# One spreading product per pair from parity-split rows, the first convolution moved ahead of the later normalisation, and new engine orders

**Profile.** One profiled execution on the slowest core, in us unless ns is written; L12 is line 12 of the kernel. 1 busy time (PEld: TensorE's weight loads), 2 busy tenths in 40 slices (PEclk: granted clock), 3 DMA queues, 4 the chain that ended last, 5 costly groups with the idle time before them and its releaser, 6 DMA issues.

```text
span 125.3 us, 2680 instructions; the slowest of 8 cores (124.2 to 125.3 us)
## 1 busy us (share of the span) xinstructions
PE 113.5 (91%) x839; PEld 103.3 (82%) x839; DVE 92.4 (74%) x235; ACT 91.8 (73%) x303; POOL 81.3 (65%) x136
## 2 busy tenths in 40 slices
PE   5578999999879799999996999999999999999970
PEld 5347956675668589999996999999999999999970
DVE  3584499988189999999998998999896643132372
ACT  2586799975999899999999572664625758727931
POOL 5029609998899959999999499997892001840000
PEclk9999999999999999999999999999999999999999
DMA  2680178700398999702800000000000000000020
GB/s 81 117 163 2 36 177 257 227 32 8 101 300 228 311 211 331 199 0 59 276 8 0 3 0 0 5 0 0 0 5 0 0 0 0 8 0 5 0 63 21
DMA packets 6686, 10.13 MB, mean 81 GB/s; under 512 B 1560, under 2 KB 3216, under 8 KB 6672
## 3 DMA queue, kind: packets, MB, share of 16 engines
q1 hardware_dynamic: 6252, 9.83, 28.4%
q10 hardware_dynamic: 420, 0.14, 0.4%
HBM read 9.67 MB, written 0.29 MB: 80 GB/s over the span
## 4 chain that ended last, share of the span: by engine, by line
PE 76%; DVE 11%; issue 4%; DMA 3%; POOL 2%; ACT 1%; SPq 1%; DVEq 0%
PE opsum L955 20%; PE hpsum L938 20%; PE ypsum L873 8%; DVE hst L1133 5%; PE vb L849 4%; DMA xs<-in_L_attn_x 3%; PE vb L839 3%; PE ypsum L955 3%; PE vb L938 3%; PE vb L729 2%; DVE vb L1108 2%; PE work L787 2%; PE work L897 1%; POOL pring L507 1%; PE opsum L795 1%
## 5 line engine op out<-in xcount | busy, mean ns | idle before, releaser
L507 POOL TENSOR_TENSOR pring<-hst,cb 128x512 f32<-128x512 f32 x32 | 40.5, 1276 | 5.3 <-DMA cb<-c_dram 4.2
L1133 DVE TENSOR_TENSOR_SCAN hst<-decays,vb 128x512 f32<-128x512 f32 x32 | 38.3, 1211 | 0.1
L671 ACT ACTIVATE hb<-hpsum,late_cols 128x128 f32<-128x128 f32 x112 | 32.0, 372 | 6.9 <-PE hpsum L938 6.2
L955 PE MATMUL opsum<-w,hb 128*128 128x128 f32 x224 | 30.6, 276 | 1.0 <-DVE acc L1188 1.0
L938 PE MATMUL hpsum<-xft,w 128*128 128x128 f32 x224 | 30.2, 276 | 0.0
L955 PEld LDWEIGHTS opsum<-w,hb 128*128 128x128 f32 x224 | 27.6, 192 | 1.2 <-DVE acc L1188 1.2
L938 PEld LDWEIGHTS hpsum<-xft,w 128*128 128x128 f32 x224 | 27.6, 192 | 0.1
L623 ACT ACTIVATE decays<-delta,Amat 128x127 f32<-128x127 f32 x64 | 19.2, 387 | 0.0
L1188 DVE SCALAR_TENSOR_TENSOR acc<-opsum,wr,acc 128x128 f32<-128x128 f32 x28 | 9.6, 344 | 10.8 <-PE opsum L955 8.5
L1108 DVE TENSOR_TENSOR vb<-du,vb 128x512 f32<-128x512 f32 x25 | 16.4, 682 | 0.7 <-PE vb L849 0.7
L873 PE MATMUL ypsum<-ident,pring 128*128 128x128 f32 x104 | 15.2, 274 | 0.6 <-POOL pring L507 0.6
(11 more groups left out here) (147 smaller groups left out, 166.5 us busy)
## 6 DMA issues: line engine op xcount, KB each, us to landing
cb<-c_dram SPq DMA_DIRECT2D x6, 512.0 KB, 6.8
w<-in_L_ffn_W SPq DMA_DIRECT2D x2, 1024.0 KB, 10.4
cb<-c_dram SPq DMA_DIRECT2D x4, 256.0 KB, 6.6
conv_raw<-in_L_attn_conv_w SPq DMA_DIRECT2D x1, 512.0 KB, 4.9
out_x<-xo SPq DMA_DIRECT2D x4, 64.0 KB, 1.5
xs<-in_L_attn_x SPq DMA_DIRECT2D x1, 192.0 KB, 3.9
win<-in_L_attn_W_in ACTq DMA_DIRECT2D x1, 128.0 KB, 2.7
wz<-in_L_attn_W_in SPq DMA_DIRECT2D x1, 128.0 KB, 5.3
```

The lines of the kernel that those rows point to most:

```text
L507: pool.tensor_tensor(pring[:, i % RP, :, :, :], hst[:, 2 * p:2 * p + 2, :, :], cb[:, c % CBUF, 2 * p:2 * p + 2, :].unsqueeze(2).broadcast_ ...
L671: last = act.activation(hb[:, i % HID, f, :], hidden_bank(c, e)[:, f * P:(f + 1) * P], ACT.Relu, bias=late_cols[:, B1C + u:B1C + u + 1])
L955: last = pe.matmul(bank[:, 0:D], hb[:, i % HID, f, :], w2[:, e, f, :], start=(f == 0), stop=(f == FC - 1), skip_group_check=True)
L1133: dve.tensor_tensor_scan(hst[:, 2 * p:2 * p + 2, :, :].rearrange("p s h t -> p (s h t)"), decays[:, slot(c), 2 * p:2 * p + 2, :, :].rearra ...
```

**Timings so far.**

- time, median of 3 runs: 127.41 us (127.29 to 143.49)
- profiled execution, its own time: 127.36 us
- its span on core 0, the slowest: 125.3 us (cores 124.2 to 125.3)
- busy TensorE / VectorE / ScalarE / GpSimd: 113.5 / 92.4 / 91.8 / 81.3 us
- chain of waits, share of TensorE / VectorE: 76% / 11%
- spreading products (L849), 128x256, x50: 11.6 us busy
- granted TensorE clock, mean of core 0: 1.000

**Computes.**

```python
x = x + layernorm(attn(layernorm(x)))        # attn: _mamba(layernorm(x)*g + b) + x
x = x + layernorm(ffn(layernorm(x)))
# _mamba: 256 channels d, 16 states n
xi, z = split(xn @ W_in)
xc = silu(causal_conv4(xi) + conv_b)
dt_lo, B, C = split(xc @ W_xp, [8, 24])      # 8 + 16 + 16 columns
delta = softplus(dt_lo @ W_dt + dt_bias)
h_t[d,n] = h_{t-1}[d,n]*exp(delta_t[d]*A[d,n]) + delta_t[d]*xc_t[d]*B_t[n]
y_t[d] = sum_n h_t[d,n]*C_t[n] + xc_t[d]*D_skip[d]
out = (y*silu(z)) @ W_out
# ffn: softmax over the two best of 8 router logits;
# sum_e w_e * (relu(x @ W1[e] + b1[e]) @ W2[e] + b2[e]), hidden width 512
```

**Change tried.** For a unit that VectorE drives, the two products, one for each state, each writing 128 tokens twice (once for each half of the channels), become one. `xd` now holds each row twice: copy 0 with the odd rows zeroed, copy 1 with the even rows zeroed. `pick` has a column for each pair with ones at both rows, so that one product gives state 2p in its first 128 columns and state 2p+1 in the next. It fills the second half of the bank, and VectorE's drive reads it with the half of the channels as a broadcast dimension. The split of the projection has two more VectorE passes to make the copies.

At the start the first convolution stands ahead of `normalize(1)`, the later transposes behind the first `x_dbl`; ScalarE's silu comes before its `turn(1)`, with the softplus table load between. Warm-up products are half as wide, in the same numbers (four at the start, three ahead of `x_dbl`, two behind the first step). `KEEP` (idle products that fill a gap) is 6 instead of 5. The reciprocal deviation used by `experts_input` goes to a PSUM column. All four order tables are new.

```diff
-WARM = [4, 3, 0, 2]
+WARM = [4, 0, 0, 0, 3, 0, 2, 0]
+RS_COL = 384
-KEEP = 5
+KEEP = 6
 TENSOR = {
-    'conv_in': [3, 6, 7, 12],
-    'gate_in': [17, 20],
-    'x_dbl': [19],
-    'time_steps': [21],
-    'turn_later': [28],
+    'conv_in': [4, 5, 8, 9],
+    'gate_in': [1, 17],
+    'x_dbl': [16],
+    'time_steps': [19],
+    'turn_later': [22],
...
 SCALAR = {
-    'silu': [16, 17],
-    'gate_silu': [18, 19],
-    'step_size': [20, 21],
+    'silu': [12, 13],
+    'gate_silu': [14, 15],
+    'step_size': [16, 17],
...
 VECTOR = {
-    'split_xdbl': [22],
-    'copy_later': [25],
+    'split_xdbl': [18],
+    'copy_later': [21],
...
-        pick = sb("pick", [XR, NST], F32R)
+        pick = sb("pick", [XR, NP], F32R)
+        parity = sb("parity", [P, 2])
-        xd = sb("xd", [XR, T], F32R)
+        xd = sb("xd", [XR, 2, T], F32R)
...
             def first_step_size():
-                act.preload_act_table_set(SOFTPLUS_TABLES)
...
-                inverse_deviation(rsc[:, c, 1:2], mvc[:, c, 1, 1:2], rsc_ready, 4 * c + 2)
+                inverse_deviation(rsc[:, c, 1:2], mvc[:, c, 1, 1:2], rsc_ready, 4 * c + 2, into=work[:, RS_COL:RS_COL + 1])
...
             act.preload_act_table_set(SILU_TABLES)
+            silu_first()
+            act.preload_act_table_set(SOFTPLUS_TABLES)
             turn(1)
-            silu_first()
             first_step_size()
...
-                    pe.matmul(bank[:, 0:P], ident[:, :], ident[:, :], start=True, stop=True)
+                    pe.matmul(bank[:, 0:P // 2], ident[:, :], ident[:, 0:P // 2], start=True, stop=True)
...
-                    for s in range(2):
-                        n = 2 * p + s
-                        last = pe.matmul(vb[i % VB][:, s, :, :], pick[:, n:n + 1].broadcast_to([XR, P]),
-                                         xd[:, span(c)].unsqueeze(1).broadcast_to([XR, NH, P]), start=True, stop=True)
-                    last.then_inc(b_filled, 1)
+                    pe.matmul(vb_flat[i % VB][:, DI:2 * DI], pick[:, p:p + 1].broadcast_to([XR, P]), xd[:, :, span(c)],
+                              start=True, stop=True).then_inc(b_filled, 1)
...
+            warm_up(vb_flat[0], WARM[1])
             turn(0)
+            warm_up(vb_flat[0], WARM[2])
             in_first()
-            turn(1)
+            warm_up(vb_flat[0], WARM[3])
             pe.wait_ge(late_loaded, 3 * 16)
             pe.transpose(vb_flat[1][:, 0:NLATE], late_rows[:, :], ident[0:NLATE, 0:NLATE]).then_inc(late_turned, 1)
-            warm_up(vb_flat[0], WARM[1])
+            warm_up(vb_flat[0], WARM[4])
             x_dbl(0)
-            warm_up(vb_flat[0], WARM[2])
+            turn(1)
+            warm_up(vb_flat[0], WARM[5])
             first_step()
-            warm_up(vb_flat[2], WARM[3])
+            warm_up(vb_flat[2], WARM[6])
...
-                dve.tensor_copy(xd[:, group(g)], work[0:XR, 0:n]).then_inc(xd_high, 1)
-                dve.wait_ge(xd_high, g + 1)
-                dve.tensor_tensor(xd[LOW_ROW:XR, group(g)], work[LOW_ROW:XR, 0:n],
-                                  xd[LOW_ROW:XR, group(g)].bitcast(F32), ALU.subtract).then_inc(xd_ready, 1)
+                dve.wait_ge(parity_made, 1)
+                for s in range(2):
+                    dve.tensor_scalar(xd[:, s, group(g)], work[0:XR, 0:n], parity[:, s:s + 1], None, ALU.mult).then_inc(xd_high, 1)
+                for s in range(2):
+                    dve.wait_ge(xd_high, 2 * g + s + 1)
+                    low = xd[LOW_ROW:XR, s, group(g)]
+                    last = dve.scalar_tensor_tensor(out=low, in0=work[LOW_ROW:XR, 0:n], scalar=parity[LOW_ROW:XR, s:s + 1],
+                                                    in1=low.bitcast(F32), op0=ALU.mult, op1=ALU.subtract)
+                last.then_inc(xd_ready, 1)
...
-                dve.tensor_tensor(v, du[:, :, span(c)].unsqueeze(1).broadcast_to([P, 2, NH, P]), v, ALU.mult).then_inc(drive_done, 1)
+                spread = vb_flat[i % VB][:, DI:2 * DI].rearrange("p (s t) -> p s t", s=2)
+                dve.tensor_tensor(v, du[:, :, span(c)].unsqueeze(1).broadcast_to([P, 2, NH, P]),
+                                  spread.unsqueeze(2).broadcast_to([P, 2, NH, P]), ALU.mult).then_inc(drive_done, 1)
...
             stats(0)
             normalize(0)
             dve.wait_ge(consts, 3)
-            dve.tensor_copy(pick[:, :], pick0[:, :]).then_inc(pick_made, 1)
+            pairs = pick0[:, :].rearrange("k (p s) -> k p s", s=2)
+            dve.tensor_tensor(pick[:, :], pairs[:, :, 0], pairs[:, :, 1], ALU.add).then_inc(pick_made, 1)
+            dve.tensor_reduce(parity[:, :], ident[:, :].rearrange("p (k s) -> p s k", s=2), AX.X, ALU.add).then_inc(parity_made, 1)
             stats(1)
+            conv_first()
             normalize(1)
-            conv_first()
             copy_late()
```

More of the change, by code:

```diff
@@ L29 @@
 TENSOR = {
-    'fill_drive': [0, 1, 2, 5, 9, 10, 14, 15, 22, 30, 33, 36, 37, 48, 50, 51, 58, 59, 71, 73, 74, 88, 91, 99, 111,
-                   114, 122, 128, 134, 148, 151, 156],
-    'conv_in': [3, 6, 7, 12],
-    'gate_in': [17, 20],
-    'x_dbl': [19],
-    'time_steps': [21],
-    'turn_later': [28],
[L37 to L46, removed]
[6 rows of a table removed]
+    'fill_drive': [0, 2, 3, 6, 7, 12, 13, 18, 21, 28, 29, 35, 39, 40, 41, 56, 60, 61, 64, 76, 77, 95, 96, 100, 110,
+                   116, 125, 130, 140, 143, 158, 161],
+    'conv_in': [4, 5, 8, 9],
[3 more added lines that the diff above has]
+    'turn_later': [22],
+    'keep': [24, 26, 27, 32, 33, 42, 43, 44, 45, 48, 49, 50],
+    'skip': [10, 37, 90, 141],
+    'sum_states': [11, 14, 15, 20, 23, 25, 30, 31, 38, 55, 57, 62, 72, 73, 78, 80, 91, 94, 97, 103, 111, 118, 129,
+                   131, 142, 153, 160, 172, 173, 175, 183, 184],
+    'turn_y': [34, 83, 135, 187],
+    'project_out': [36, 86, 138, 190],
+    'turn_f': [46, 101, 150, 199],
+    'router': [47, 105, 155, 202],
+    'turn_weights': [63, 121, 174, 214],
+    'output_biases': [67, 126, 177, 218],
[6 rows of a table added]
                239, 240],
@@ L55 @@
 SCALAR = {
-    'decay': [0, 1, 2, 3, 4, 5, 6, 7, 8, 9, 10, 11, 12, 13, 14, 15, 23, 24, 25, 27, 28, 29, 30, 32, 33, 34, 36, 37,
-              39, 40, 41, 42, 43, 45, 51, 54, 56, 60, 63, 64, 68, 69, 70, 72, 79, 81, 82, 85, 87, 88, 89, 90, 93, 95,
-              99, 101, 102, 109, 112, 116, 118, 130, 133, 156],
-    'silu': [16, 17],
-    'gate_silu': [18, 19],
-    'step_size': [20, 21],
-    'first_decay': [22, 44, 80],
-    'turn_y': [26, 67, 104, 131],
-    'deviation_out': [31, 71, 107, 135],
@@ L65 @@
[L65 to L72, removed]
@@ L73 @@
-    'deviation_o': [149, 150, 159, 168],
+    'decay': [0, 1, 2, 3, 4, 5, 6, 7, 8, 9, 10, 11, 18, 19, 21, 22, 23, 24, 25, 26, 27, 28, 29, 30, 33, 34, 35, 36,
+              38, 39, 41, 42, 44, 45, 49, 50, 51, 58, 59, 64, 65, 67, 68, 69, 76, 79, 80, 87, 89, 95, 96, 97, 104,
+              115, 116, 122, 126, 127, 129, 135, 138, 142, 167, 168],
+    'silu': [12, 13],
+    'gate_silu': [14, 15],
+    'step_size': [16, 17],
+    'first_decay': [20, 32, 72],
+    'turn_y': [31, 66, 99, 130],
+    'deviation_out': [37, 70, 102, 134],
@@ new lines @@
+    'deviation_in': [40, 75, 106, 136],
+    'turn_f': [43, 78, 108, 140],
+    'route_exps': [48, 83, 113, 145],
+    'turn_weights': [53, 90, 120, 152],
+    'begin_sum': [57, 93, 123, 154],
+    'relu': [46, 47, 52, 54, 55, 56, 60, 61, 62, 63, 71, 73, 74, 77, 81, 82, 84, 85, 86, 88, 91, 92, 94, 98, 100,
+             101, 103, 105, 107, 109, 110, 111, 112, 114, 117, 118, 119, 121, 124, 125, 128, 131, 132, 133, 137, 139,
+             141, 144, 147, 148, 149, 150, 151, 153, 155, 156, 157, 158, 159, 161, 162, 163, 164, 165],
@@ L74 @@
+    'deviation_o': [143, 146, 160, 166],
 }
 VECTOR = {
-    'split_xdbl': [22],
-    'copy_later': [25],
[L78 to L93, removed]
+    'split_xdbl': [18],
@@ new lines @@
+    'copy_later': [21],
+    'drive': [0, 2, 6, 8, 9, 14, 19, 20, 23, 24, 25, 34, 37, 38, 39, 53, 56, 57, 58, 66, 67, 79, 84, 85, 91, 95, 99,
+              104, 109, 113, 122, 128],
+    'add_carry': [1, 4, 7, 10, 11, 16, 22, 27, 29, 31, 32, 40, 44, 45, 47, 54, 59, 61, 65, 68, 74, 81, 86, 87, 94,
+                  98, 105, 110, 116, 117, 125, 130],
+    'scan': [3, 5, 12, 13, 15, 17, 26, 28, 30, 35, 36, 42, 48, 50, 51, 55, 60, 63, 71, 72, 76, 82, 90, 96, 97, 101,
+             106, 115, 119, 127, 129, 132],
@@ L94 @@
+    'gate': [33, 69, 102, 135],
+    'residual': [41, 73, 108, 137],
+    'add_input': [43, 77, 111, 139],
+    'experts_input': [46, 80, 114, 140],
+    'top_two': [49, 88, 120, 145],
+    'softmax': [52, 93, 126, 147],
+    'add_expert': [62, 64, 70, 75, 78, 83, 89, 92, 100, 103, 107, 112, 118, 121, 124, 131, 133, 134, 136, 138, 141,
+                   142, 146, 148, 150, 151, 152, 153, 154, 157, 158, 159],
+    'output_stats': [123, 144, 149, 160],
+    'output': [143, 155, 156, 161],
 }
 GPSIMD = {
```

(26 more changed lines are left out.)

**Forecast.** The prediction took TensorE to bound the kernel from about 44 us on, and the first chunk's start-up chain before that. Sum: 127.4 - 1.9 - 1.0 + 0.2 = 124.7 us; predicted 124.6 us, range 123.1 to 126.6.

**After the run.** The edit cost 10.4% of the run time.

The kernel after took 140.7 us (median of 4 executions, 140.35 to 140.85). The ratio to the kernel before, over its executions near 127.3 us, is 1.104, with a 95% interval of 1.101 to 1.108: slower by 10%. All four executions had four cores at a granted TensorE clock of about 0.83, while two of the four executions of the kernel before, at 143.3 and 143.5 us, are left out of the comparison, so that the ratio sets a lowered clock beside a full one.

What follows compares the result with a forecast made beforehand.

Steps and rivals of the forecast that it cites:

- One product instead of two, 1.9 us off a stretch bound by TensorE: Chunks 2 and 3: 16 pairs each save one spreading product of 0.12 us, 1.9 us; nine earlier pairs count nothing.
- The start, 1.0 us for the convolution ahead of the later normalisation: First chunk's start-up chain: convolution no longer waits for later normalisation, transposes and warm-ups; 1.0 of 3.1 us recovered.
- The added passes and the idle product, 0.2 us: Projection splits: two more VectorE passes each, plus one more idle product, mostly under other waits; cost 0.2 us.
- The new orders, taken at nothing: The new order tables for the engines: counted as no gain and no loss.
- The rival, that VectorE paces, new orders open waits on TensorE and the freed time becomes idle at 127.9 us,: Scans: VectorE paces, drives stay 512 wide, freed time idles, added passes paid in full, 127.9 us; no separate chance given.

**Why the prediction was wrong.**

**The main cause of the measured 140.7 us is the granted clock of TensorE: where the clock is kept, the same instructions take 125.5 us.** On four of eight cores it fell from 1.00 to 0.81 at 20 to 24 us and stayed there but for a stretch at 1.2 GHz; those cores took 138.4 to 139.0 us, the other four 122.4 to 123.5 us. Unchanged, the kernel after took 125.5 us in six later executions on one chip and 125.8 us in six on another, with no core at 0.81. The kernel before shows a step of the same size: on three chips it took 127.7 to 127.9 us (medians) where the clock was kept, and 141.7 to 143.8 us in the 12 of 40 executions in which a pair of cores fell.

What the experiments did not settle is why all four first executions of the kernel after had the fall. Its odds are not those of the chip alone. On the two chips on which both kernels ran side by side, the kernel before fell in 10 of 28 executions and the kernel after in none of 12. The four kernels with the new orders (the kernel after, and it with the old start, with wide warm-ups or with two products) fell together in none of 38 later executions, and the two kernels with the old orders but the one product in, in 2 of 13. So in the later sets the new orders show the fall less often, and in the first set they had it each time, on two pairs of cores each, with the kernel before at 143 us in two of four. That the change raises the odds on some chips or at some moments and lowers them on others is not ruled out. Which chip the first set ran on is not recorded.

**The step that failed** is the one that the sum never wrote down: it took every duration at the clock of the profile of before (1.000) and carried it to all eight cores. The times of before had a warning in them, 143.49 us beside 127.29 and 127.41, and the forecast gave that no chance. What the runs showed in its place is a clock of 0.81 on two pairs of cores and 15 us more. A range of 123.1 to 126.6 us had no place for an execution with two cores at 0.81.

**One product instead of two, 1.9 us off a stretch bound by TensorE: right in size with the new orders, and wrong in its ground.** Putting the second product and the short split back into the kernel after raised it from 125.77 to 127.69 us, 1.92 us. The price of 0.12 us each, times 16 pairs, held. It is what one more product adds in the chain; the mean duration of one in the page before, 334 ns, would have said nearly three times as much. But the one product alone, on the old orders, made the kernel slower, 128.8 against 127.9 us, and cores that kept the full clock lost as well, 125.4 against 125.0 us. The ground given was that TensorE bounds the kernel from 44 us on, read from windows at 50 to 60 and 92 to 104 us. Between 60 and 70 us on core 0 of the kernel before it was busy for only 9.01 of 10 us, and with the one product alone for 8.88, while ScalarE was busy for 9.71 and 9.94. With the new orders it was busy for 10.00 of 10 there. So with the old orders the products saved in the middle became idle time: from VectorE's first accumulation of an expert's output to its ninth it took 22.69 us before, and 22.66 with the one product, which left out nine products between them. Which wait holds the old order there was not tested.

**The start, 1.0 us for the convolution ahead of the later normalisation: too large with the new orders.** With the old start order in the kernel after the time was 126.15 us, ratio 0.987 (0.984 to 0.991), against 0.982 and 0.984 for the kernel after on other chips: 0.4 to 0.7 us, though the intervals overlap. The cores at full clock took 124.1 against 123.5 us. In the trace the step-size products of the first chunk begin 0.4 us earlier. The time that the normalisation gave up was taken by the convolution, and the transposes went ahead of the step-size products.

**The added passes and the idle product, 0.2 us.** The four passes of the later split last 0.57 us each, 1.2 us more in all. With the new orders the one product and its passes together brought 1.92 us, as much as was reckoned for the product alone, so the passes seem to cost next to nothing there; on the old orders they are 1.2 of the 1.4 us by which the scan behind them began later. The idle product was not tested by itself.

**The new orders, taken at nothing: too small, and not a term of its own.** The kernel after with the old orders took 127.04 us (median of the three executions with every core at 0.98 or more; a fourth, with one core at 0.96, took 129.55), and with the new ones 125.5 to 125.8: about 1.3 to 1.5 us across chips on which the kernel before agreed within 0.2 us. On the very chip of the 127.04 us, the kernel after with wider warm-ups, a difference that was worth nothing elsewhere (125.60 against 125.54), took 125.63. But with two products left in, the new orders and the new start together brought nothing: 127.69 us, ratio 1.000 (0.998 to 1.002). The parts do not add up one by one. The new start and narrow warm-ups, too, were worth 1.7 us on the old orders with the one product (128.78 against 127.04) and about 0.5 on the new.

**The sum.** Where the clock was kept, 127.9 us became 125.5 and 127.7 became 125.8, 1.6 to 1.8% faster. The forecast of 124.6 us (its terms add up to 124.7) was 0.9 to 1.2 us too low for those executions, and 16 us too low for those that were measured first. That it came near to the others is in part luck: the product's 1.9 us needed orders that were counted at nothing.

**The rival, that VectorE paces, new orders open waits on TensorE and the freed time becomes idle at 127.9 us,** did not come about with the new orders: on a core of the kernel after that kept the clock VectorE was busy 9.69 of 10 us from 50 to 60 us, but TensorE still 10.00 of 10, and the 1.9 us were gained. Its picture of freed time that becomes idle fits the one product on the old orders, at 128.8 us, where ScalarE was busier than VectorE between 60 and 70 us (9.94 against 9.41 us).

**What to carry to other kernels.**

Look at span and granted clock of every core before explaining a difference; two groups of cores with one program, 123 and 139 us, are no matter of instruction order. When one kernel's executions all have a lowered clock and the other's only in part, run the unchanged kernel again, on more than one chip, before taking the change apart: here two different edits, the old start order and wider warm-ups, seemed to cure a fall that the unchanged kernel did not show in twelve later executions. Price the removal of a product by what it adds to the chain, 0.12 us here, and look for windows in which the engine is idle, over the whole stretch and not in two places: there the saving is lost. And put each part of a change in alone as well as taking it out: here neither half gained anything by itself, and both together gained 2 us.

**What was not expected of the hardware.**

The granted clock had a third value, 0.81, which came over neighbouring pairs of cores (0 and 1, 2 and 3, 4 and 5, 6 and 7) and never over one core of a pair alone, in executions where the other cores of the same die kept 1.00. The kernel before showed it in 12 of 40 executions on three chips, with one pair in eleven of them and two pairs in one. In the first four executions of the kernel after there were two pairs each, one per die.

A stretch at 1.2 GHz need not cost anything: in six executions of the kernel after on one chip the 31 cores with a mean clock of 0.978 to 0.99 took 122.9 us on average, the 17 with 0.99 or more took 123.5. Core 0 of the profiled one had such a stretch at 28 to 34 us, where its chain of waits ran through ScalarE's table loads and decays. In the kernel before with the one product alone it did go with a cost: 126.8 us for the cores with the lowest mean clock against 125.4 for those that kept it, and there a group of four products in the chain took 1.71 us instead of 0.86.
